# Softplus by four squared factors on ScalarE and VectorE in place of a series on GpSimd

## What was changed

Softplus is max(x, 0) + log(1 + e) with e = exp(-|x|). The log is now e times a polynomial of degree 8 in e, fitted on the host and split into four quadratic factors, each a square plus a constant. ScalarE computes each square with its scale and bias; VectorE adds the constant and multiplies into the running product, one fused operation a factor. VectorE also does the positive part with its sum (one operation) and the product with x. GpSimd has none of the softplus any more, and the reciprocal with its two neighbours is gone. The squares pass through a buffer of two slots. For chunks 1 to 3 the squares stand in steps 2 to 5 of the chunk before, the products in steps 3 to 6, the rest in step 7. For chunk 0 of rows 1 to 3 two squares and two products stand ahead of head 0 of the second attention, the others in it.

```diff
+STRETCH, FACTORS = fitted_log1p(8)
+NF = len(FACTORS)
-def chain_slot(k):
-    return 3 + k // 2 if k < 6 else k
 # ScalarE
+                def factor(c, k):
+                    wait1(e_ok, c + 1)
+                    if NF * c + k >= 2:
+                        wait1(fold_ok, NF * c + k - 1)
+                    factor_ok.by(go(fb[:, k % 2, :], zb[:], ACT.Square, scale=STRETCH, bias=shift[:, k:k + 1]))
...
-                    if i % NS == 1 and i // NS + 1 < NC:
-                        fall(i // NS + 1)
+                    c, n = divmod(i, NS)
+                    if c + 1 < NC:
+                        if n == 1:
+                            fall(c + 1)
+                        if 2 <= n < 2 + NF:
+                            factor(c + 1, n - 2)
...
                         if ahead:
                             fall(0)
+                            factor(0, 0)
+                            factor(0, 1)
...
                     exps2(first, [3, 2, 1, 0])
+                    if c == 0 and ahead:
+                        factor(0, 2)
+                        factor(0, 3)
 # VectorE
-                def argument(c):
-                    wait1(e_ok, c + 1)
-                    step(ts(z2b[:], zb[:], 2.0, None, ALU.add))
-                    step(nc.vector.reciprocal(z2b[:], z2b[:]))
-                    z_ok.by(tt(zb[:], z2b[:], zb[:], ALU.mult))
+                def fold(c, k):
+                    q = dtv[:, c % 2, :]
+                    wait1(factor_ok, NF * c + k + 1)
+                    if k:
+                        wait1(fold_ok, NF * c + k)
+                    elif c >= 2:
+                        wait1(dA_ok, NS * (c - 1))
+                    fold_ok.by(stt(q, fb[:, k % 2, :], FACTORS[k][1], q if k else zb[:], ALU.add, ALU.mult))
+                def inputs(c):
+                    q = dtv[:, c % 2, :]
+                    wait1(fold_ok, NF * (c + 1))
+                    step(stt(q, du[:, c, :], 0.0, q, ALU.max, ALU.add))
+                    dug_ok.by(tt(du[:, c, :], q, uc[:, c, :], ALU.mult))
...
-                    if n == 3 and c + 1 < NC:
-                        argument(c + 1)
+                    if c + 1 < NC:
+                        if 3 <= n < 3 + NF:
+                            fold(c + 1, n - 3)
+                        if n == 3 + NF:
+                            inputs(c + 1)
...
                     if c == 0 and ahead:
-                        argument(0)
+                        fold(0, 0)
+                        fold(0, 1)
                     for h in range(first, last_head + 1):
...
+                        if ahead and h == 0:
+                            fold(0, 2)
+                            fold(0, 3)
+                            inputs(0)
 # GpSimd
-                def chain(c, k):
-                    z, z2, q = zb[:], z2b[:], dtv[:, c % 2, :]
-                    if k == 0:
-                        wait1(z_ok, c + 1)
-                        if c >= 2:
-                            wait1(dA_ok, NS * (c - 1))
-                        gsm.by(tt(z2, z, z, ALU.mult))
-                    elif k == 1:
-                        gsm.by(ts(q, z2, SERIES[0], SERIES[1], ALU.mult, ALU.add))
-                    elif k < 10:
-                        if k % 2 == 0:
-                            gsm.by(tt(q, q, z2, ALU.mult))
-                        else:
-                            gsm.by(ts(q, q, SERIES[(k + 1) // 2], None, ALU.add))
-                    elif k == 10:
-                        gsm.by(tt(q, q, z, ALU.mult))
-                    elif k == 11:
-                        gsm.by(ts(z2, du[:, c, :], 0.0, None, ALU.max))
-                    elif k == 12:
-                        gsm.by(tt(q, q, z2, ALU.add))
-                    else:
-                        dug_ok.by(tt(du[:, c, :], q, uc[:, c, :], ALU.mult))
-                    if k < CHAIN:
-                        wait1(gsm, gsm.n)
-                        pool.sem_inc(met, 1)
...
-                if ahead:
-                    for k in range(CHAIN + 1):
-                        chain(0, k)
```

More of the change, by code:

```diff
@@ L17, with fitted_log1p @@
 AX = mybir.AxisListType
[L20 to L26, removed]
+def fitted_log1p(degree):
+    e = (np.cos(np.pi * (np.arange(400) + 0.5) / 400) + 1.0) / 2.0
+    y = np.log1p(e) / e
+    line = np.polynomial.chebyshev.Chebyshev.fit(e, y, degree, domain=[0.0, 1.0], w=1.0 / y)
+    coef = line.convert(kind=np.polynomial.Polynomial, domain=[-1, 1], window=[-1, 1]).coef
+    roots = [z for z in np.polynomial.polynomial.polyroots(coef) if z.imag > 0]
+    assert len(roots) == degree // 2 and coef[-1] > 0
+    s = float(coef[-1]) ** (1.0 / degree)
+    return s, [(-s * z.real, (s * z.imag) ** 2) for z in roots]
 P = 128
@@ L61 @@
 FOLDS = 4 * ND
-SERIES = [float(x) for x in fitted_atanh(5)[::-1]]
-CHAIN = 13
+STRETCH, FACTORS = fitted_log1p(8)
+NF = len(FACTORS)
 UNITS = 2 * H1
@@ L166, in build @@
         cq, sq, ck, sk = (rb(n, [P, NT, 2, 64]) for n in ("cq", "sq", "ck", "sk"))
-        minus_half = rb("minus_half", [P, 4])
+        minus_half, shift = rb("minus_half", [P, 4]), rb("shift", [P, NF])
         xT = rb("xT", [P, ND, T])
@@ L194, in build @@
         xdbl, dtv = rb("xdbl", [XR, T]), rb("dtv", [P, 2, T])
-        zb, z2b = rb("zb", [P, T]), rb("z2b", [P, T])
+        zb, fb = rb("zb", [P, T]), rb("fb", [P, 2, T])
         bcr = rb("bcr", [P, RING, 2, T])
@@ L231, in build @@
         vs1, vsm, vs2 = signal("v_step1", V_STEPS1), signal("v_stepm", V_STEPSM), signal("v_step2", V_STEPS2)
-        gs1, gsm, gs2 = signal("g_step1", 3 * NT), signal("g_stepm", NC * CHAIN), signal("g_step2", 2 * NT + KV * NT)
+        gs1, gs2 = signal("g_step1", 3 * NT), signal("g_step2", 2 * NT + KV * NT)
         q1_ps, k1_ps, v1_ps = signal("q1_ps", HB), signal("k1_ps", 1), signal("v1_ps", 1)
@@ L249, in build @@
         e_ok, dA_ok = signal("e_ok", NC), signal("dA_ok", STEPS)
-        xc_ok, abs_ok, z_ok = signal("xc_ok", NC), signal("abs_ok", NC), signal("z_ok", NC)
+        xc_ok, abs_ok, factor_ok, fold_ok = signal("xc_ok", NC), signal("abs_ok", NC), signal("factor_ok", NF * NC), signal("fold_ok", NF * NC)
         dbu_ok, scan_ok, y_fin = signal("dbu_ok", STEPS), signal("scan_ok", STEPS), signal("y_fin", NC)
@@ L301, in build @@
             (xpw, a["xpw"].rearrange("(c p) r -> p c r", p=P)), (dtw, a["dtw"]), (dtb, a["dtb"]),
-            (a_neg, a["alog"].rearrange("(c p) n -> p c n", p=P)), (dskip, a["dskip"]),
+            (shift, a["shift"]), (a_neg, a["alog"].rearrange("(c p) n -> p c n", p=P)), (dskip, a["dskip"]),
             (anw, a["anw"]), (fnw, a["fnw"]), (gatew, a["gatew"].rearrange("(k p) e -> p k e", p=P)),
@@ L842, in slot @@
                         decay(i + 2)
-                    if i % NS == 1 and i // NS + 1 < NC:
-                        fall(i // NS + 1)
-                return pad, silu, x_dbl, delta, fall, slot
+                    c, n = divmod(i, NS)
[4 more added lines that the diff above has]
+                            factor(c + 1, n - 2)
+                return pad, silu, x_dbl, delta, fall, factor, slot
             def project1(wait, wait1, some):
@@ L906, in second_attention @@
             def second_attention(wait, wait1, r, ahead):
-                pad, silu, x_dbl, delta, fall, slot = mixer(wait, wait1)
+                pad, silu, x_dbl, delta, fall, factor, slot = mixer(wait, wait1)
                 def hidden_out(t):
@@ L1039, in _ @@
             fall(0)
+            for k in range(NF):
+                factor(0, k)
             first_attention(wait, wait1, 0, lambda u: unit_steps(u, False), slot)
@@ L1120, in slot @@
                         absolute(c + 1)
-                    if n == 3 and c + 1 < NC:
-                        argument(c + 1)
+                    if c + 1 < NC:
[3 more added lines that the diff above has]
+                            inputs(c + 1)
                     if n == 2 and c:
                         finish(c - 1)
-                return taps, absolute, argument, finish, slot
+                return taps, absolute, fold, inputs, finish, slot
             def first_attention(wait, wait1, r, steps_of, slot, finish):
@@ L1206, in second_attention @@
                 step = stepper(vs2, wait)
-                taps, absolute, argument, finish, slot = mixer(wait, wait1, r + 1)
+                taps, absolute, fold, inputs, finish, slot = mixer(wait, wait1, r + 1)
                 def rotate(src, t, cos, sin):
@@ L1364, in _ @@
             wait, wait1 = waits(v, fixed(-1))
-            taps, absolute, argument, finish, slot = mixer(wait, wait1, 0)
+            taps, absolute, fold, inputs, finish, slot = mixer(wait, wait1, 0)
             for c in range(NC):
@@ L1368, in _ @@
             absolute(0)
-            argument(0)
+            for k in range(NF):
+                fold(0, k)
+            inputs(0)
             first_attention(wait, wait1, 0, lambda u: unit_steps(u, False), slot, finish)
@@ L1375, in _ @@
```

(20 more changed lines are left out.)

## What the kernel has to compute

```python
x = silu(conv(in_proj(hidden)) + conv_b)                  # (4, 512, 512)
dt_low, Bm, Cm = split(x_proj_w @ x, [16, 32])
dt = softplus(dt_proj_w @ dt_low + dt_proj_b)             # log(1 + exp(.))
A = -exp(A_log)                                           # 16 states a channel
# for every token:
state = state * exp(dt * A) + (dt * x) * B
y = sum over states of state * C
y = (y + D * x) * silu(z)
```

## The kernel as it stood

| | before |
|---|---|
| time, median of 3 | 2809.64 us (2808.6 to 2817.9) |
| the profiled execution, its own time | 2814.49 us |
| its span in the profile | 2812.6 us |
| PE busy | 2246.1 us (80%) |
| DVE (VectorE) busy | 1592.5 us (57%) |
| ACT (ScalarE) busy | 954.8 us (34%) |
| POOL (GpSimd) busy | 925.0 us (33%) |

### Its profile

One profiled execution on the slowest core, in us unless ns is written; L12 is line 12 of the kernel. 1 busy time (PEld: TensorE's weight loads), 2 busy tenths in 40 slices (PEclk: granted clock), 3 DMA queues, 4 the chain that ended last, 5 costly groups with the idle time before them and its releaser, 6 DMA issues. The chain is left out here.

```text
span 2812.6 us, 31833 instructions
## 1 busy us (share of the span) xinstructions
PE 2246.1 (80%) x8079; PEld 1162.3 (41%) x8080; DVE 1592.5 (57%) x2487; ACT 954.8 (34%) x2343; POOL 925.0 (33%) x854
## 2 busy tenths in 40 slices
PE   2676779889898889889978889998899834888870
PEld 0232234444444444445434444443455522445440
DVE  3298875778667667774865777667544420111116
ACT  1243323333455243333723333455233311222210
POOL 0377732536512155544223536512200022000006
PEclk8677689999989989998999999989999967999995
DMA  7133411233332113333212233331100046411127
GB/s 272 73 131 123 146 60 69 83 112 135 116 125 77 69 53 113 112 124 138 99 39 69 83 112 135 124 118 69 59 31 30 1 169 227 144 58 54 52 65 223
DMA packets 109567, 287.74 MB, mean 102 GB/s; under 512 B 14016, under 2 KB 15552, under 8 KB 107216
## 3 DMA queue, kind: packets, MB, share of 16 engines
q1 hardware_dynamic: 104272, 269.00, 27.5%
q0 software_dynamic: 5120, 16.78, 1.8%
HBM read 242.86 MB, written 42.88 MB: 102 GB/s over the span
## 5 line engine op out<-in xcount | busy, mean ns | idle before, releaser
L1432 POOL TENSOR_TENSOR hc<-st,bcr 128x512 f32<-128x512 f32 x256 | 349.7, 1366 | 675.1 <-DVE st L1117 528.0
L1117 DVE TENSOR_TENSOR_SCAN st<-dA,dBu 128x512 f32<-128x512 f32 x256 | 374.2, 1462 | 30.3 <-DVE dBu L1112 0.4
L494 PE MATMUL ps<-hc,ident 128*128 128x512 f32 x512 | 309.7, 699 | 101.5 <-POOL hc L1432 77.1
L456 PE MATMUL ps<-wring,xT 128*128 128x512 f32 x768 | 344.1, 598 | 2.0 <-ACT xT L912 2.0
L456 PE MATMUL ps<-wring,attnT 128*128 128x512 f32 x640 | 281.6, 596 | 10.0 <-DVE attnT L1140 6.3
L1112 DVE TENSOR_TENSOR dBu<-du,bcr 128x512 f32<-128x512 f32 x256 | 214.2, 837 | 59.4 <-POOL du L1419 37.7
L832 ACT ACTIVATE dA<-dtv,a_neg 128x512 f32<-128x512 f32 x256 | 182.5, 720 | 155.6 <-POOL du L1419 95.0
L1785 DVE TENSOR_TENSOR hmid<-gact,ps 128x352 f32<-128x352 f32 x39 | 20.3, 522 | 378.0 <-ACT gact L1713 318.9
L451 PE MATMUL ps<-ident,prob 128*128 128x128 f32 x1280 | 202.1, 287 | 33.4 <-ACT turned L986 28.2
L456 PEld LDWEIGHTS ps<-wring,xT 128*128 128x128 f32 x768 | 144.6, 192 | 182.4 <-issue 179.6
L676 PE MATMUL ps<-kv,qT 128*128 128x512 f32 (+3 forms) x512 | 183.3, 479 | 35.0 <-ACT prob L957 33.5
(11 more groups left out here) (192 smaller groups left out, 3431.1 us busy)
## 6 DMA issues: line engine op xcount, KB each, us to landing
bcr<-bc_scratch SPq DMA_DIRECT2D x256, 512.0 KB, 3.6
wring<-in_qw SPq DMA_DIRECT2D x16, 1024.0 KB, 5.1
wring<-in_ow SPq DMA_DIRECT2D x16, 1024.0 KB, 6.1
wgu<-in_wgu SPq DMA_DIRECT2D x8, 1408.0 KB, 6.7
slot_scratch<-x SPq DMA_DIRECT2D x1, 9984.0 KB, 32.3
xin<-slot_scratch SPq DMA_DIRECT2D x39, 256.0 KB, 2.6
y_scratch<-yo SPq DMA_DIRECT2D x39, 256.0 KB, 2.0
wring<-in_kvw SPq DMA_DIRECT2D x8, 1024.0 KB, 8.5
```

The lines of the kernel that those rows point to most:

```text
L456: last = mm(dst, lhs(k), rhs(k), start=(k == 0), stop=(k == n - 1))
L494: ya_ps.by(mm(ps[:, 7, :], ident[:], hc[:, i % RING, :], start=(n == 0), stop=(n == NS - 1)))
L1117: scan_ok.by(nc.vector.tensor_tensor_scan(st[:, i % RING, :], dA[:, i % AHEAD, :], dBu[:, i % 2, :], 0.0, ALU.mult, ALU.add))
L1432: hc_ok.by(tt(hc[:, i % RING, :], st[:, i % RING, :], bcr[:, i % RING, 1, :], ALU.mult))
```

## On the chip

Change in run time: -3.3%.

The kernel after takes 2720.38 us (median; 2717.52 to 2724.19) against 2813.39 us before, measured beside it: a ratio of 0.9674, 95% interval 0.9655 to 0.9693, or 93 us less between the medians. The forecast was 2771 us with a range down to 2750 us.

A forecast was written before the change was run, and what follows sets the result against it. The prediction took TensorE to bound rows 1 to 3, VectorE to pace row 0's first attention, and the softplus to hold each row's first step. Sum: 2810 - 16 - 17 - 6 = 2771 us, between 2750 and 2792.

The forecast's parts named there:

- the two places: Row 0's first attention, said to be paced by VectorE, and ahead of a row's first step, where everything waits for the softplus.
- GpSimd quieter, worth 6 us in all: With GpSimd rid of 14 operations per chunk, some VectorE products stretched to 1.80 us return towards 0.69: 6 us saved.
- The wait ahead of row 0's first step: Row 0, chunk 0: softplus ready near 108 us instead of 127.8, step 0 starting near 111.5: 16 us saved.
- the row maxima that the wait used to hide: Row 0: two row maxima, 1.22 us and a small operation each, then come ahead of step 0.
- The same wait in rows 1 to 3: VectorE's 20.6 us of waits in three places for the softplus result go, 17 us of them counted as saved.
- the allowance for TensorE's queued work: Rows 1 to 3: only 17 of 20.6 us of waits counted, because TensorE had some work queued.
- VectorE's own work as even: VectorE's softplus work: 3.35 us plus two short operations before, six operations at 0.67 to 0.69 us after.
- trusting the fused products: VectorE's fused products expected at 0.67 us, since that form never passed 0.69 us while plain products reached 1.80.
- The way to the other side: 96 new VectorE operations stretched to 1.80 us, half of 100 us on the path: about 2827 us; slower had chance 0.02.

## Afterwards

### Why the prediction missed the size

The prediction had the direction and the two places, but put the gain at 39 us where 93 us were measured, and the time of 2720 us fell below its range, 2750 to 2792 us.

**The main cause of the measured outcome** is that GpSimd lost 14 operations on 128x512 tiles per chunk, which had held back the steps of the scan and, at the head of every row, its first step. At the head of row 0 they were 20.4 of the 25.8 us from the Exp to the first step; the new chain made it 8.9. With the old softplus put back for the first chunk of every row alone, the time was 48 us over the kernel after. About 55 of the 94 us of span lie in the steps: with the old softplus put back for the other three chunks alone, the span was 56.3 us longer than in the kernel after, and the median 51 us. With GpSimd's old operations put back in row 0 alone, on scratch tiles that nothing reads, the first 48 of the row's 64 steps took 194.3 us; the kernel before took 194.0 us for them, the kernel after 166.9. So in the steps of row 0 it is the load on GpSimd, not the reciprocal, not the earlier result. In rows 1 to 3 no run separates these.

**The step that failed** is the term "GpSimd quieter, worth 6 us in all". It measured 27 us in row 0 and 28 us in rows 1 to 3. The prediction took row 0 as paced by VectorE, which was busy for 63 and 62 us in the two stretches of 70 us from 170 to 310 us. Part of that busy time was an effect of GpSimd, and GpSimd's queue had no place in the account. In the second half of chunk 0 GpSimd had 30.0 us of work in 33.3 us, its product for the step standing in line behind a series operation of 1.3 to 2.4 us. Two things in the trace of the kernel before would have told it: GpSimd's own busy time in the same two stretches, 53 and 51 of 70 us; and VectorE waiting 12 times in row 0, 15.5 us in all, for the transfer of the `bcr` rows, which is released by GpSimd's product. What such waits cost was never added up. The lengthened products were seen (0.69 us median, 1.80 at most) but only priced as a few, where the scans (1.22 us alone, 2.12 and more beside GpSimd) were not looked at: their mean in chunks 0 to 2 of row 0 fell from 1.68 to 1.47 us. Over these 48 steps VectorE's idle time fell by 15.3 us and its busy time by 11.8 us, which are the 27.1 us gained.

**The wait ahead of row 0's first step** was forecast at 16 us. With the old softplus put back for chunk 0 alone, the first scan of row 0 came 17.2 us later. Right in mechanism and size (before and after differ by 18.8 us, as the Exp also began 1.9 us earlier, for a reason that no run isolates); the row maxima that the wait used to hide did come behind the softplus, as forecast.

**The same wait in rows 1 to 3** was forecast at 17 us, from 20.6 us of VectorE's waits less something for TensorE's queue. Putting the old softplus of the first chunks back cost 25 us in these rows: 18.7 us ahead of their first scans and 6.5 us behind them, with 22.1 us of waits. So on the whole nothing was absorbed, which the allowance for TensorE's queued work had assumed. A possible reason for the part beyond the wait, which no run isolates, is that VectorE's three operations with the reciprocal stood in one block of 4.5 us between two heads' row maxima, and now two short products stand there.

**VectorE's own work as even** held: 71.2 us before and 76.2 us after, over all chunks. In chunk 0 of row 0, the first eight steps, in which this work lies for the next chunk, took 31.0 and 30.0 us. The prediction's reason for trusting the fused products, that this form never passed 0.69 us, was wrong all the same: they stayed at 0.66 to 0.69 us in the kernel after because no series operation was there and the 59 of 80 that met GpSimd's product of a step all began 0.2 us ahead of it. The new product with x began behind one in 12 of 16 chunks and took 1.64 us there, where 0.69 was forecast. With GpSimd's old operations run on scratch tiles in row 0, the median of the nine later fused products was 1.03 us, and the sum with the positive part took 1.68 us:

```profile
L1121 DVE SCALAR_TENSOR_TENSOR dtv<-fb,dtv x9: 658/1025/1026, 126.1 to 266.8; 128x512 f32<-128x512 f32 x9
```

**The way to the other side**, all 96 new VectorE operations stretched to 1.80 us and half of it on the path, hardly happened: 12 of them, the products with x just named, were stretched.

**What stays open.** How the gain in the steps divides between the queue and the lengthening in the kernel before is not settled. Operations on 128x8 tiles, which nothing reads, put into GpSimd's queue in row 0 cost 15.5 us in the 48 steps, by the queue and the ring alone, where such operations on 128x512 tiles cost 27.4 us, with GpSimd filled a little longer than by the old series (76 us beside its 48 products, against 73 us). But the two ways stand in for each other, as VectorE meets GpSimd less where it waits: the kernel before had 14.9 us of waits for the ring in those steps, the one with the 128x512 operations on scratch tiles 3.3 us, and both took 194 us. A deeper ring would tell them apart; it was not tried. The two shares are also known to some 6 us only: with the old softplus put back for the first chunks alone, the median was 48 us over the kernel after and the profiled span 41.7 us; for the other three chunks it was 51 and 56.3 us. No run tells why 6.5 us of the first chunks' share fell behind the first scans.

### What to carry to other kernels

Where a step passes through three engines, ask of each engine what it has to do between two steps, the small helper work included, and compare stretches with that work to stretches without it: here the second half of the chunk with no softplus to prepare ran at 2.8 us a step before the change, the second halves of the others at 4.2, and these fell to 3.1. An engine that is busy for a third of the span (GpSimd, 33%) can hold up a stage, and a busy VectorE may be busy because it shares something with it. Before moving elementwise work off an engine, look also at which ring slots that engine's next product sets free, and which transfer starts on it.

### What the runs showed of the hardware

VectorE operations with two SBUF operands and GpSimd operations on 128x512 tiles lengthen each other: `dBu` went from 0.69 to 1.80 us, the scan from 1.22 to 2.12 us, GpSimd's one-input operation from 1.49 to 2.39 us. The Trainium skill, SBUF — State Buffer, "Who interferes with whom", says that a VectorE instruction with two SBUF inputs contends with a GpSimd instruction that reads SBUF, and that the shared ports are an exclusive lock: the one that comes first has them for its whole instruction, and the other is blocked. The traces agree where GpSimd's operation is a product of two 128x512 tiles. In the timeline of the kernel before, a scan began at 170.13 us, 1.03 us before GpSimd's product on 128x512 ended, and took 0.89 us longer than alone; a `dBu` at 168.24 us had 1.25 us of such an operation ahead of it and took 1.11 us longer. In the kernel after, the 39 scans and `dBu` that began with 1.0 to 1.2 us of GpSimd's product left took 0.86 to 1.08 us longer. The fused products that began 0.2 us ahead of it kept their 0.67 us, and it took 1.58 us where it takes 1.26 alone.

Beside other operations of GpSimd the traces show less than a lock for the whole instruction, and there the measurement decides. A `dBu` that began at 172.33 us in the kernel before, 1.19 us before the end of the one-input operation of 2.39 us, took only 0.18 us longer than alone. An operation on a narrow tile did not hold VectorE up at all. The power on 128x8 takes 1.65 us; 32 scans began while one was under way, up to 1.55 us before its end, and all took 1.22 to 1.23 us. A fused product that did take 1.70 us had met GpSimd's product on 128x512 instead:

```profile
122.18 1.65 POOL L1438 TENSOR_TENSOR j<-jz 128x8 f32<-128x8 f32 x1
...
123.11 1.22 DVE L1147 TENSOR_TENSOR_SCAN st<-dA,dBu 128x512 f32<-128x512 f32 x1
124.01 1.77 POOL L1438 TENSOR_TENSOR j<-jz 128x8 f32<-128x8 f32 x1 [0.18 <-POOL j L1438]
124.25 0.67 DVE L1122 SCALAR_TENSOR_TENSOR dtv<-fb,dtv 128x512 f32<-128x512 f32 x1
...
126.05 1.85 POOL L1452 TENSOR_TENSOR hc<-st,bcr 128x512 f32<-128x512 f32 x1 [0.27 <-POOL j L1438]
...
126.75 1.70 DVE L1122 SCALAR_TENSOR_TENSOR dtv<-fb,dtv 128x512 f32<-128x512 f32 x1
```

So the narrow operations filled GpSimd's queue without lengthening VectorE's work, as they were meant to. VectorE's scaling of row maxima on 128x2 (`nmx1b`), 0.17 us at best, took up to 1.11 us in the kernels before and after. Squares on ScalarE took 0.70 to 0.75 us on 128x512, and in the steps of row 0 they sat between Exp operations without a table load.
